# A mixture-of-experts kernel whose expert tiles add into the output tensor instead of into a scratch tensor

## The diff under test

The graph layer stores x to the output itself, the slots add into the output, and the scratch tensor `sums` and its copy are gone. Lanes without a row need other rows to add their zeros to: for each expert, the new code finds rows of one strip of 128 that do not belong to the expert, or do so at ranks beyond the slots concerned. It does so from the ranks in the first two tiles of the first route (`beside`), by comparing them with all lanes (`beside_places`, twice 8 x 128 columns), by matmuls that turn the comparison into a list for each expert (`loose`), a transpose, and two small matmuls that pick the list of each slot's expert (`lone`, `free`). In `follows` the limit goes from 1 to 2, so that `due` makes the first two slots of an expert wait for the add before them instead of the first alone. The splits of the last weights (`low_part`) are spread between the new steps.

```diff
@@ graph_layer
-            sp.dma_start(of_unit(sums, unit), acc[:, unit.tile:unit.tile + unit.count, :]
+            sp.dma_start(of_unit(added_to, unit), acc[:, unit.tile:unit.tile + unit.count, :]
...
-        paged_by.step(pool.tensor_scalar(follows[:, :], page_at[:, :], 1.0, None, ALU.is_ge))
+        paged_by.step(pool.tensor_scalar(follows[:, :], page_at[:, :], 2.0, None, ALU.is_ge))
+        for k in range(2):
+            paged_by.step(pool.tensor_scalar(after_all[:, k:k + 1], lane, float(k * P), None, ALU.add))
+            paged_by.step(pool.tensor_scalar(counted[:, k:k + 1], lane, float(k * P + 1), None, ALU.add))
...
-        pool.dma_start(sums[N:N + P, :], zeros).then_inc(cleared, 16)
...
             if unit.u == 0:
                 dve.wait_ge(number_set, 1)
+                step(dve.scalar_tensor_tensor(beside[:, :, :], ps_rank[:, unit.tile:unit.tile + 2, :], -1.0,
+                                              after_all[:, :].unsqueeze(2).broadcast_to([P, 2, E]), ALU.mult, ALU.add))
+                step(dve.scalar_tensor_tensor(beside[:, :, :], mask[:, 0, 0:2, :], -float(N), beside[:, :, :], ALU.mult,
+                                              ALU.add))
...
+        def beside_places(k):
+
+            if k:
+                dve.wait_ge(loose_made, k)
+            dve.tensor_tensor(beside_hot, consts[:, at_const["lane"]].unsqueeze(1).broadcast_to([P, E, P]),
+                              beside[:, k, :].unsqueeze(2).broadcast_to([P, E, P]), ALU.is_equal).then_inc(beside_made, 1)
+
+        def loose_rows():
+
+            dve.wait_ge(loose_made, 2)
+            dve.tensor_scalar(loose[:, :], ps_loose, consts[:, at_const["row"]], -1.0, ALU.subtract, ALU.add
+                              ).then_inc(loose_ready, 1)
+
...
         def owners():
...
+            dve.wait_ge(loose_turned_made, 1)
+            dve.tensor_copy(loose_turned, ps_turned)
+            step(dve.tensor_scalar(ex[:, 2, :], ex[:, 2, :], 1.0, None, ALU.is_le))
...
+            dve.tensor_tensor(lone[:, :, :], page_hot[:, :, :], find[:, 0:2, 2:3].broadcast_to([P, 2, E]), ALU.mult)
...
+        def lone_slots_copied():
+
+            dve.wait_ge(lone_made, 1)
+            dve.tensor_copy(lone_slots, ps_lone).then_inc(lone_copied, 1)
+
+        def free_rows():
+
+
+            dve.wait_ge(free_made, 1)
+            step(dve.tensor_scalar(free, ps_free, number[:, routes[0].tile:routes[0].tile + 1], None, ALU.add))
+
         def tables():
 
-            lane = consts[:, at_const["row"]]
             dve.wait_ge(slots_made, 1)
             dve.tensor_scalar(ids[:, :], ps_slots[:, 0, :], float(N), float(N - 1), ALU.add, ALU.min)
-            step(dve.tensor_scalar(owner[:, 0, :], ps_slots[:, 0, :], 0.0, lane, ALU.is_equal, ALU.mult))
+            step(dve.scalar_tensor_tensor(owner[:, 0, :], ps_slots[:, 0, :], 0.0, free, ALU.is_equal, ALU.mult))
             dve.scalar_tensor_tensor(dst[:, :], ps_slots[:, 0, :], float(N), owner[:, 0, :], ALU.add, ALU.add)
...
         slots(routes[-1])
+        beside_places(0)
+        for n in AFTER[3][:1]:
+            low_part(n)
+        beside_places(1)
+        for n in AFTER[3][1:2]:
+            low_part(n)
+        loose_rows()
         own_places(routes[-1])
         owners()
-        for n in AFTER[3]:
+        for n in AFTER[3][2:3]:
             low_part(n)
+        lone_slots_copied()
+        for n in AFTER[3][3:]:
+            low_part(n)
+        free_rows()
         tables()
...
         ranks(routes[-1])
+        for k in range(2):
+            pe.wait_ge(beside_made, k + 1)
+            for e in range(E):
+                last = pe.matmul(ps_loose[:, e:e + 1], beside_hot[:, e, :], counted[:, k:k + 1],
+                                 start=(k == 0 and e == 0), stop=(k == 1), skip_group_check=True)
+            last.then_inc(loose_made, 1)
+        pe.wait_ge(loose_ready, 1)
+        pe.transpose(ps_turned, loose[:, :], ident).then_inc(loose_turned_made, 1)
...
+        for c in range(PAGES // P):
+            last = pe.matmul(ps_lone, lone[:, c, :], owner[:, c, :], start=(c == 0), stop=(c == PAGES // P - 1),
+                             skip_group_check=True)
+        last.then_inc(lone_made, 1)
+        pe.wait_ge(lone_copied, 1)
+        pe.matmul(ps_free, loose_turned, lone_slots, start=True, stop=True, skip_group_check=True).then_inc(free_made, 1)
         pe.wait_ge(notes_loaded, 16)
@@ experts
-    @block.sync
-    def _(sp):
-        all_added(sp)
-        sp.dma_start(out[0:N // 2, :], sums[0:N // 2, :]).then_inc(out_stored, 16)
-        sp.wait_ge(out_stored, 16 * 2)
...
-            pool.indirect_dma_start(sums, bass.IndirectOffsetOnAxis(ap=dst[:, q:q + 1].bitcast(U32), axis=0),
+            pool.indirect_dma_start(out, bass.IndirectOffsetOnAxis(ap=dst[:, q:q + 1].bitcast(U32), axis=0),
                                     yo[:, q % 2, :], None, compute_op=ALU.add).then_inc(added[q % 2], 16)
...
-        all_added(act)
-        act.dma_start(out[N // 2:N, :], sums[N // 2:N, :]).then_inc(out_stored, 16)
```

More of the change, by code:

```diff
@@ L346, in numbered, with graph_layer @@
         self.holders = [holders[k] for k in late] + holders[RING:]
-def graph_layer(nc, ctx, x, adj, adj_rows, w, gate_w, gate_b, b1, b2, const, rows, notes, sums, consts, at_const, acc,
+def graph_layer(nc, ctx, x, adj, adj_rows, w, gate_w, gate_b, b1, b2, const, rows, notes, added_to, consts, at_const, acc,
                 ids, dst, gates, tile_expert, due, raw, weights, spare, b1a, b2a):
@@ L411, in graph_layer @@
     before_it = sb("before_it", [1, SLOTS])
-    find = sb("find", [P, 4, 2])
+    find = sb("find", [P, 4, 3])
+    beside = sb("beside", [P, 2, E])
+    after_all = sb("after_all", [P, 2])
+    counted = sb("counted", [P, 2], BF16)
     spot = sb("spot", [P, 2, 2, TOGETHER])
@@ L436, in graph_layer @@
     room = room[:, P * NOTE * PAGES // P + PAGES // P * SLOTS:]
-    hots_at = E * NT + 4 * E
+    hots_at = E * NT + 6 * E
+    beside_hot = room[:, hots_at:hots_at + E * P // 2].bitcast(BF16).rearrange("p (e j) -> p e j", j=P)
+    loose_turned, lone_slots = room[0:E, 0:P], room[0:E, P:P + SLOTS]
+    free = consts[:, at_const["before"]][:, 3 * E:3 * E + SLOTS]
+    lone = consts[:, at_const["before"]][:, 0:2 * E].rearrange("p (c e) -> p c e", e=E)
+    loose = consts[:, at_const["before"]][:, 2 * E:3 * E]
     def lane_hot(n):
@@ L456, in graph_layer @@
     ps_new = ps_y[:, 1, NT + NT * E:NT + NT * E + E]
+    ps_loose = ps_y[:, 0, 0:E]
+    ps_turned = ps_y[0:E, 0, P:2 * P]
+    ps_lone = ps_y[0:E, 0, 2 * P:2 * P + SLOTS]
+    ps_free = ps_x[:, 1, 0:SLOTS]
     const_loaded = sem("const_loaded")
@@ L469, in graph_layer @@
     v_step = sem("v_step")
+    beside_made = sem("beside_made")
+    loose_made = sem("loose_made")
+    loose_ready = sem("loose_ready")
+    loose_turned_made = sem("loose_turned_made")
+    lone_ready = sem("lone_ready")
+    lone_made = sem("lone_made")
+    lone_copied = sem("lone_copied")
+    free_made = sem("free_made")
     moments_ready = sem("moments_ready")
@@ L606, in store @@
             else:
-                sp.wait_ge(cleared, 16 * (1 + PAGES // P))
-            sp.dma_start(of_unit(sums, unit), acc[:, unit.tile:unit.tile + unit.count, :]
+                sp.wait_ge(cleared, 16 * (PAGES // P))
+            sp.dma_start(of_unit(added_to, unit), acc[:, unit.tile:unit.tile + unit.count, :]
                          ).then_inc(x2_stored[unit.u % 2], 16)
@@ L735, in _ @@
             pool.dma_start(pages[:, k, :], zeros).then_inc(cleared, 16)
-        pool.wait_ge(cleared, 16 * (1 + PAGES // P))
+        pool.wait_ge(cleared, 16 * (PAGES // P))
         for kind, b in plan.script:
@@ L793, in exps @@
             else:
-                act.wait_ge(cleared, 16 * (1 + PAGES // P))
+                act.wait_ge(cleared, 16 * (PAGES // P))
             for n in range(unit.tile, unit.tile + unit.count):
@@ L870, in store @@
             act.dma_start(of_unit(rows, unit), xh[:, unit.u % 2, 0:unit.count, :]).then_inc(last_stored[0], 16)
-            act.dma_start(of_unit(sums, unit), acc[:, unit.tile:unit.tile + unit.count, :]
+            act.dma_start(of_unit(added_to, unit), acc[:, unit.tile:unit.tile + unit.count, :]
                           ).then_inc(last_stored[1], 16)
@@ L1136, in owners @@
         def owners():
-            pick = room[:, E * NT:E * NT + 4 * E].rearrange("p (c k e) -> p c k e", c=2, k=2)
-            step(dve.tensor_tensor(pick, page_hot[:, :, :].unsqueeze(2).broadcast_to([P, 2, 2, E]),
-                                   ex[:, 0:2, :].unsqueeze(1).broadcast_to([P, 2, 2, E]), ALU.mult))
+            pick = room[:, E * NT:E * NT + 6 * E].rearrange("p (c k e) -> p c k e", c=2, k=3)
+            dve.wait_ge(loose_turned_made, 1)
+            dve.tensor_copy(loose_turned, ps_turned)
+            step(dve.tensor_scalar(ex[:, 2, :], ex[:, 2, :], 1.0, None, ALU.is_le))
+            step(dve.tensor_tensor(pick, page_hot[:, :, :].unsqueeze(2).broadcast_to([P, 2, 3, E]),
```

(16 more changed lines are left out.)

## The computation

```python
def reference(x, adj, w, gate_w, gate_b, w1, b1, w2, b2):
    A = adj + eye(4096)                           # x: 4096 x 256
    d = rsqrt(sum(A, axis=1))
    y = (A * d[:, None] * d[None, :]) @ layernorm(x)
    x = x + elu(y @ w)
    n = layernorm(x)
    logits = n @ gate_w + gate_b                  # 8 experts, 2 per row
    vals, idx = top_k(logits, 2)
    weights = sum(one_hot(idx, 8) * softmax(vals)[..., None], axis=1)
    h = relu(einsum('sh,ehf->sef', n, w1) + b1)   # 512 wide
    o = einsum('sef,efh->seh', h, w2) + b2
    return x + einsum('seh,se->sh', o, weights)
```

## Where the time went without the edit

| | |
|---|---|
| median of 3 executions | 800.8 us (799.07 to 801.5) |
| profiled execution, time and span | 803.97 us, 801.9 us |
| granted TensorE clock, mean | 0.946 of full |
| TensorE busy | 717.8 us, 90% |
| VectorE busy | 540.3 us, 67% |
| ScalarE busy | 390.7 us, 49% |
| GpSimd busy | 305.9 us, 38% |
| DMA traffic | 160.11 MB, mean 200 GB/s |

### One profiled run, no edit

One profiled execution on the slowest core, in us unless ns is written; L12 is line 12 of the kernel. 1 busy time (PEld: TensorE's weight loads), 2 busy tenths in 40 slices (PEclk: granted clock), 3 DMA queues, 4 the chain that ended last, 5 costly groups with the idle time before them and its releaser, 6 DMA issues. The chain is left out here.

```text
span 801.9 us, 16256 instructions
## 1 busy us (share of the span) xinstructions
PE 717.8 (90%) x5452; PEld 680.4 (85%) x5453; DVE 540.3 (67%) x1072; ACT 390.7 (49%) x549; POOL 305.9 (38%) x410
## 2 busy tenths in 40 slices
PE   6999999999999999999999532599999999999980
PEld 6999999999999999999999522488888888888860
DVE  4778876867767758767667656466767667666750
ACT  4979766455556546757545433033333333433330
POOL 3000000001000001423878760267777768777740
PEclk9999999999999999999999855599999999999995
DMA  9999998567685758775987796134444444444436
GB/s 330 400 416 419 415 409 321 208 223 305 274 297 181 265 191 316 266 247 198 218 174 175 150 256 186 40 54 74 73 69 76 68 73 70 77 66 72 72 47 216
DMA packets 52663, 160.11 MB, mean 200 GB/s; under 512 B 7104, under 2 KB 32832, under 8 KB 40000
## 3 DMA queue, kind: packets, MB, share of 16 engines
q1 hardware_dynamic: 35824, 136.89, 49.4%
q0 software_dynamic: 15648, 19.34, 14.9%
q10 hardware_dynamic: 1136, 3.15, 1.2%
HBM read 141.20 MB, written 22.34 MB: 204 GB/s over the span
## 5 line engine op out<-in xcount | busy, mean ns | idle before, releaser
L1263 PE MATMUL ps_prod<-w1r,w2r 128*128 128x256 f32 x1472 | 270.1, 284 | 3.2 <-DVE w1l L975 1.6
L1263 PEld LDWEIGHTS ps_prod<-w1r,w2r 128*128 128x128 f32 x1472 | 231.1, 192 | 3.6 <-DVE w2r L950 3.5
L1263 PE MATMUL ps_prod<-w1l,w2r 128*128 128x256 f32 x736 | 208.3, 283 | 0.0
L950 DVE TENSOR_TENSOR w2r<-raw,w2r 128x2048 fp32r<-128x2048 f32 x53 | 121.4, 2290 | 79.8 <-ACT w2r L773 79.7
L773 ACT ACTIVATE w2r<-raw 128x2048 fp32r<-128x2048 f32 x53 | 101.4, 1914 | 123.9 <-PE ps_prod L1263 77.1
L1263 PEld LDWEIGHTS ps_prod<-w1l,w2r 128*128 128x128 f32 x736 | 141.2, 192 | 0.0
L1513 POOL DMA_INDIRECT sums<-yo,dst x71 | 112.8, 1588 | 47.0 <-ACT yo L1542 42.9
L1263 PE MATMUL ps_x<-w1r,w2r 128*128 128x256 f32 x576 | 105.7, 284 | 2.2 <-DVE w1l L975 1.3
L1537 ACT ACTIVATE hr<-ps_ht 128x512 fp32r<-128x512 f32 x71 | 42.4, 597 | 117.2 <-PE ps_ht L1630 117.2
L1263 PEld LDWEIGHTS ps_x<-w1r,w2r 128*128 128x128 f32 x576 | 90.5, 192 | 2.4 <-issue 1.5
L1558 DVE TENSOR_TENSOR h<-ps_h,b1a 128x512 f32<-128x512 f32 x71 | 77.7, 1095 | 20.2 <-PE ps_h L1599 19.8
(11 more groups left out here) (199 smaller groups left out, 1350.4 us busy)
## 6 DMA issues: line engine op xcount, KB each, us to landing
raw<-adj_in SPq DMA_DIRECT2D x53, 1024.0 KB, 8.4
raw<-adj_rows_in SPq DMA_DIRECT2D x20, 1024.0 KB, 9.8
spare_r<-adj_rows_in SPq DMA_DIRECT2D x9, 1024.0 KB, 8.3
spare_l<-adj_in SPq DMA_DIRECT2D x7, 1024.0 KB, 8.8
spare_l<-adj_rows_in SPq DMA_DIRECT2D x6, 1024.0 KB, 11.6
ring_end<-w_in SPq DMA_DIRECT2D x9, 512.0 KB, 15.1
acc<-x_in SPq DMA_DIRECT2D x8, 512.0 KB, 11.5
spare_r<-adj_in SPq DMA_DIRECT2D x4, 1024.0 KB, 10.0
```

The source lines that it names most:

```text
L950: dve.tensor_tensor(al[:, b.n % 2, :, :], ring(b.slot), ar[:, b.n % 2, :, :].bitcast(F32), ALU.subtract).then_inc(a_low, 1)
L1263: last = pe.matmul(halves[b.group.half][:, i, :], lhs, rhs, start=(b.first and sub == 0 and i % 2 == 0 and q == 0), stop=(b.closes and sub ...
```

## Measured

Change in run time: -0.82%.

| | before | after |
|---|---|---|
| median of 20 executions | 800.27 us (796.61 to 806.53) | 793.94 us (789.15 to 801.04) |
| ratio | | 0.9918, 95% interval 0.9895 to 0.9941 |
| profiled execution, time and span | 803.97, 801.9 us | 791.89, 790.1 us |

The change makes the kernel faster by 0.8%, 6.6 us by the ratio; one execution of the changed kernel, 801.04 us, counts as slow and is left out of the ratio. The forecast of 789.8 us was 4.1 us too low, and the time lies just above its range, which ended at 793.5. The two profiled executions differ by more than 6.6 us, namely by 11.8 us of span, so they cannot simply be subtracted: the one of before took 3.7 us more than the median of its kernel, the one of after 2.0 us less.

The account below looks back on a forecast made before the run. The prediction took TensorE to set the pace of the slots, unchanged, with the change acting at the end and in the gap: 800.8 - 15.2 + 4.2 = 789.8 us, range 787.0 to 793.5.

Parts of the forecast that it names:

- The direction: Whole kernel: faster by over 0.3% given a chance of 0.94, within 0.3% 0.03, slower 0.03.
- the value of the copy: End of kernel: removing the copy saves 15.2 us, the program ending about 0.3 us after the last add lands.
- The gap between the graph layer and the experts: Between graph layer and experts: added work for the ranks lengthens this stretch by 4.2 us in sum.
- the comparisons: In the gap, on VectorE: two added comparisons of 1,024 columns cost about 2.4 us.
- the two waits for TensorE: In the gap: two more hand-overs to TensorE and back, partly hidden behind moved weight splits, cost 0.4 us.
- the small operations: In the gap, on VectorE: some seven added operations at 0.2 us each cost 1.4 us.
- The waits: In the slots: each expert's second tile also waits for the add before it; taken as absorbed, 0 us.
- Adds into the output instead of the scratch tensor: In 71 slots: later landings add 17.8 us in all, giving 807.6 us; any slower outcome had chance 0.03.

## Afterwards

### Why the prediction was wrong

The direction was right and the sum was 4.1 us too good. One term carries the miss.

The step that failed is the value of the copy. The forecast took the whole 15.2 us from the issue of the copy to its landing as saved, because nothing else ran then, and let the program end 0.3 us after the last add has landed, that is, after its data is in memory. Something did run: a drain of 4.31 us with which GpSimd ends its part of the program. Before, it lay under the copy (786.44 to 790.75 us, with the copy until 801.53). With the copy gone, the program ends 4.73 us after the landing. So the end fell from 15.64 us to 4.73 us, which is 10.9 us and not 15.2. With the copy alone taken out of the kernel before, the end was 4.72 us too, and the time 0.9884 of the kernel before (0.985 to 0.9917), where a copy worth its full length would have given 0.981. With the final wait moved from GpSimd to SyncE in the changed kernel, the drain followed straight on the issue of the last add and the end shrank to 2.38 us after the landing. The drain is thus shown to be what bounds the end.

The gap between the graph layer and the experts was right in sum, in part by luck. Two comparisons, some small operations and two hand-overs to TensorE were put at 4.2 us; from VectorE's first operation on the last routes to the table that the first gather needs, the kernel went from 15.99 to 20.24 us, plus 4.25. Of this the comparisons took 2.27 us (2.4 forecast) and the two waits for TensorE 0.85 (0.4 forecast), which leaves about 1.1 for the small operations (1.4 forecast): two terms too high made up for one too low. In the kernel without the copy, where none of this work is added, the gap stayed at 15.99.

The waits were right. The second slot of each expert now waits for the add before it, and GpSimd's waits for landings grew from 9.2 us (8 waits) to 19.4 us (15 waits). The same waits added to the kernel without the copy gave 0.9881 against 0.9884: they cost nothing that can be measured, as TensorE sets the pace of the slots and GpSimd has idle time to catch up in.

Adds into the output instead of the scratch tensor, named as the way to a slower kernel, land no later: 3.63 us for the last add after, 3.64 us before.

With the one term mended and the 20 executions of before as the base, the sum is 800.3 - 10.9 + 4.25 = 793.6 us, and 793.94 was measured. The main cause of the outcome is that 15.64 us of copy at the end became 4.73 us of drain; of the 10.9 us gained, the ranks in the gap took 4.25 back. The range was no help: a gap longer by 2 to 7 us, which it was said to allow for, gives 787.6 to 792.6 us, and it left no room for an end that is worth less.

The two profiled executions alone would have told another story, since they differ by 11.8 us. Of that, 5.9 us lie ahead of VectorE's first operation on the last routes, which began at 490.13 us before and at 484.20 after. The kernel without the copy has the same code as the kernel before up to there and began it at 485.80, so most of this is no work of the change. The timelines show what it hangs on: just ahead of it VectorE splits a weight (`w2l`), for which ScalarE must have made the other part (`w2r`), and ScalarE waits for that weight's transfer. In the kernel before (first two lines) and the changed one:

```profile
487.90 2.00 ACT L841 ACTIVATE w2r<-ring_end 128x1024 fp32r<-128x1024 f32 x2 [1.03 <-DMA ring_end<-w_in]
488.99 1.23 DVE L1164 TENSOR_TENSOR w2l<-ring_end,w2r 128x1024 fp32r<-128x1024 f32 x1 [0.96 <-ACT w2r L841]
```

```profile
481.97 1.06 ACT L863 ACTIVATE w2r<-ring_end 128x1024 fp32r<-128x1024 f32 x1 [2.73 <-DMA ring_end<-w_in]
483.06 1.22 DVE L1217 TENSOR_TENSOR w2l<-ring_end,w2r 128x1024 fp32r<-128x1024 f32 x1 [2.66 <-ACT w2r L863]
```

What makes this start differ by up to 6 us from one execution to the next, beyond that it follows this transfer, was not tried.

### What to carry to other kernels

Before the whole of a tail is counted as saved, look for what each engine still does under it, in the instruction records as well as in the views: instructions that the page doesn't count as busy, such as a drain, become the end when the cover is gone. A kernel whose last DMAs are issued from GpSimd can leave the wait for them to another engine, so that GpSimd's drain runs while they land: here the end shrank from 4.73 to 2.38 us in the trace, while the gain in time, 0.9879 against 0.9918, is not clear of the intervals. And where executions differ by a per cent, compare stages inside the traces of several kernels, not two spans.

### What the runs showed of the hardware

GpSimd's drain at the end of the program took 4.31 us in the four traces where it came after the landing of the last add, and in the fifth, where it came straight behind the add, it ended 4.31 us after the issue of the add was over. SyncE's took 0.01 us.

A start of the slots that comes earlier is not always passed on in full. The table of engine shares over the first 15 us of the slots, from the first transpose on, in the kernel before, after, without the copy, without it but with the further waits, and after with the wait on SyncE (stretch, length, busy time and count of PE, PEld, DVE, ACT, POOL, granted clock, DMA share, GB/s):

```profile
511.06:526.06 15.00, 13.16 (x61) 10.60 (x62) 6.35 (x13) 3.12 (x7) 5.13 (x5) 0.68 0.15 45
```

```profile
509.24:524.24 15.00, 13.17 (x55) 10.61 (x56) 5.97 (x13) 3.12 (x7) 4.86 (x5) 0.63 0.15 45
```

```profile
506.73:521.73 15.00, 13.16 (x60) 10.61 (x61) 6.36 (x13) 3.13 (x7) 5.14 (x5) 0.67 0.15 45
```

```profile
505.90:520.90 15.00, 12.89 (x66) 10.26 (x67) 7.36 (x15) 4.13 (x9) 6.23 (x6) 0.82 0.23 54
```

```profile
512.04:527.04 15.00, 13.16 (x59) 10.60 (x60) 6.36 (x13) 3.13 (x7) 5.33 (x5) 0.66 0.16 45
```

After its idle time in the gap, TensorE runs at 0.5 of full speed, 1.2 GHz, and goes to 2.4 GHz somewhere in these 15 us of nearly steady work: the sooner, the higher the mean granted clock, and the more matmuls (the first count) get done. The time from the first gather to the first add goes with it: 16.53 us at a mean of 0.63, 15.94 to 16.06 us at 0.66 to 0.68, and 14.27 us at 0.82. From the first add to the last the five traces differ by only 0.9 us (258.50 to 259.42 us). So executions that do the same work there differ by up to 2.3 us in this stretch; the changed kernel began the slots 1.8 us sooner than the kernel before and lost 0.6 us of it. The traces show that clock and time go together; no run changed the clock alone.
